# A state-space layer with an FP4 feed-forward: x transposed by DMA a step ahead, and the filter's setup divided anew between VectorE and GpSimd

**Profile.** One profiled execution on the slowest core, in us unless ns is written; L12 is line 12 of the kernel. 1 busy time (PEld: TensorE's weight loads), 2 busy tenths in 40 slices (PEclk: granted clock), 3 DMA queues, 4 the chain that ended last, 5 costly groups with the idle time before them and its releaser, 6 DMA issues.

```text
span 561.5 us, 13319 instructions
## 1 busy us (share of the span) xinstructions
PE 478.2 (85%) x4981; PEld 332.7 (59%) x4981; DVE 531.4 (95%) x685; ACT 404.7 (72%) x571; POOL 220.2 (39%) x328
## 2 busy tenths in 40 slices
PE   0003487689989999999999999999999999999996
PEld 0000444255555567777777777777777777776675
DVE  6999999899999999999999999999999999999987
ACT  6959789879888876666766666666666767666554
POOL 1399832845544541111111111133332333337770
PEclk9999859799999999999999999999999999999999
DMA  5990005152221046253535353435353544426998
GB/s 164 351 321 1 1 20 187 23 175 95 95 94 54 5 134 187 77 171 94 152 99 147 96 160 97 140 95 168 95 169 95 144 122 126 139 76 134 191 175 178
DMA packets 101956, 70.82 MB, mean 126 GB/s; under 512 B 8864, under 2 KB 101536, under 8 KB 101792
## 3 DMA queue, kind: packets, MB, share of 16 engines
q1 hardware_dynamic: 94624, 62.73, 38.0%
q0 software_dynamic: 7280, 7.34, 8.6%
HBM read 61.28 MB, written 16.12 MB: 138 GB/s over the span
## 4 chain that ended last, share of the span: by engine, by line
PE 62%; DVE 26%; issue 6%; ACT 3%; POOL 2%; DMA 0%; SPq 0%; DVEq 0%; ACTq 0%; POOLq 0%
PE ps L1356 32%; PE ps L1374 10%; PE ps L1376 5%; PE ps L1365 5%; PE ps L1389 4%; PE ps L1393 4%; DVE work L968 3%; DVE work L1052 3%; DVE work L963 2%; DVE sm L926 2%; DVE work L992 2%; PE ps L1344 2%; DVE xh L1030 2%; DVE work L1000 1%; DVE work L976 1%
## 5 line engine op out<-in xcount | busy, mean ns | idle before, releaser
L1356 PE MATMUL ps<-wgu,work 128*128 128x512 f16 (+1 forms) x1152 | 243.9, 367 | 15.2 <-DVE work L992 15.0
L1356 PEld LDWEIGHTS ps<-wgu,work 128*128 128x128 f16 x1152 | 110.2, 99 | 126.6 <-issue 14.0
L693 ACT ACTIVATE work<-ps,con 128x704 f32<-128x704 f32 x64 | 54.3, 848 | 96.4 <-PE ps L1356 96.3
L1374 PE MATMUL ps<-wdh,work 128*128 128x256 f16 x704 | 87.2, 272 | 0.3 <-ACT work L688 0.2
L688 ACT COPY work<-ps 128x1408 f16<-128x1408 f16 x64 | 84.9, 1327 | 2.8 <-PE ps L1365 2.7
L549 POOL TENSOR_TENSOR gbuf<-gbuf,xh 128x256 f32<-128x256 f32 (+1 forms) x42 | 37.8, 930 | 94.0 <-DVE work L976 86.8
L963 DVE SCALAR_TENSOR_TENSOR work<-work 128x960 f32<-128x960 bf16 (+2 forms) x67 | 72.5, 1119 | 0.3 <-ACT work L708 0.2
L949 DVE TENSOR_TENSOR work<-work,ps 128x960 f32<-128x960 f32 (+2 forms) x67 | 71.4, 1105 | 1.2
L968 DVE SCALAR_TENSOR_TENSOR work<-work 128x1920 f16<-128x1920 bf16 (+3 forms) x36 | 69.7, 1936 | 1.2
L1374 PEld LDWEIGHTS ps<-wdh,work 128*128 128x128 f16 x704 | 65.3, 98 | 7.6 <-ACT work L688 0.4
L926 DVE TENSOR_REDUCE sm<-work 128x120 f32<-128x1920 f32 (+2 forms) x33 | 68.0, 2059 | 1.3
(11 more groups left out here) (156 smaller groups left out, 685.7 us busy)
## 6 DMA issues: line engine op xcount, KB each, us to landing
work<-kpad SPq DMA_DIRECT2D x64, 512.0 KB, 3.8
gbuf<-u_rev SPq DMA_DIRECT2D x4, 2048.0 KB, 18.7
work<-L_attn_u SPq DMA_DIRECT2D x32, 256.0 KB, 3.4
out<-gbuf POOLq DMA_DIRECT2D x7, 1024.0 KB, 11.5
work<-L_attn_u SPq DMA_DIRECT2D x1, 1024.0 KB, 5.5
out<-gbuf SPq DMA_DIRECT2D x3, 256.0 KB, 3.0
work<-L_ffn_w_down SPq DMA_DIRECT2D x1, 704.0 KB, 6.6
work<-L_ffn_w_gate SPq DMA_DIRECT2D x1, 640.0 KB, 4.6
```

The lines of the kernel that those rows point to most:

```text
L1356: last = T.matmul(p_gu[:, a:b], xT[par][:, t, c, :], wgu[:, part, c % 2, a:b], start=(n == 0), stop=(n == len(todo) - 1))
L1374: T.matmul(dst, hT[t][:, c, :], wdh[:, c, :], start=(c == 0), stop=False)
```

**Starting point.**

| what | value |
|---|---|
| time before, median of 3 runs | 563.04 us (562.21 to 564.03) |
| the profiled execution's own time | 563.28 us |
| its span in the trace | 561.5 us |
| granted clock of TensorE, mean | 0.977 |
| busy: TensorE, VectorE, ScalarE, GpSimd | 478.2, 531.4, 404.7, 220.2 us |
| 309 to 363 us (54 us of the steps): TensorE, VectorE, ScalarE, GpSimd busy | 54.00, 51.97, 35.63, 9.03 us |
| the same stretch: share of the DMA engines' time | 0.45 |
| 174 to 201 us (27 us, steps before the convolution): the same four | 24.28, 26.16, 22.15, 13.69 us |
| chain that ended last, shares: TensorE, VectorE, issue, ScalarE, GpSimd | 62%, 26%, 6%, 3%, 2% |

**Reference program.**

```python
def reference(u, D, Lambda_re, Lambda_im, log_dt, W_re, W_im, w_gate, w_up, w_down):
    x = layernorm(u)                            # u: (8, 1024, 256) f32
    dt = exp(log_dt)                            # (256,)
    Lam = -exp(Lambda_re) + 1j * Lambda_im      # (64,)
    S = exp((dt[:, None] * Lam)[:, :, None] * arange(128))
    k = einsum('hn,hnl->lh', W_re + 1j * W_im, S).real      # filter, 128 taps for each of 256 columns
    s = causal_convolution(x, k) + x * D        # along the sequence
    # fp4_linear rounds both operands in blocks of 16 to the grid 0, .5, 1, 1.5, 2, 3, 4, 6 times a scale
    h = silu(fp4_linear(x, w_gate)) * fp4_linear(x, w_up)   # w_gate, w_up: (704, 256)
    g = silu(fp4_linear(h, w_down))                         # w_down: (256, 704)
    return u + s * g
```

**Modification.** There are three groups of edits. (1) From pair 1 on, x is transposed by a DMA from `xhl` to `xT`, issued by SyncE; TensorE's transposes and ScalarE's copies of x are gone but for pair 0. SyncE's loop over the steps is written out. (2) The 16 stores of the filter are issued four to a step in steps 2 to 5, not together in step 2; `a_scale` of group 15 is made whole in step 2 (before: halves in the first pass and step 3), the subtraction that makes the filter's low part stands later in GpSimd's step 1, and some weight copies stand ahead of others. (3) In the filter's setup, angle groups 0 and 1 (of 4) are subtracted on GpSimd, with MAGIC taken off by ScalarE before; groups 2 and 3 stay on VectorE, behind the reduction of the weights. GpSimd scales the weights before it adds the two products, and the second filter factor stands after two of the three weight scalings. TensorE does four weight transposes ahead of the filter's matmuls.

```diff
@@ buffers of the setup @@
+        TURNS = (2, 3, 0, 1)
+        turn_at = [kk[:, 8 * r:8 * r + 8, :] for r in TURNS[0:2]] + [
+            ps[:, 2048 * i:2048 * i + 2048].rearrange("p (r h) -> p r h", r=8) for i in range(2)]
+        angle_at = [uu[:, 8 * r:8 * r + 8, :] for r in TURNS]
@@ SyncE @@
-            for it in range(PEEL):
-                load_x(it + 3, (it + 1) % 2)
-                if it == 2:
-                    store_filter()
-                copy_input(it)
...
+            def x_transpose(p):
+
+                sp.wait_ge(x_hl, p * 2 + 2)
+                after(sp, gu_p, p * 2 - 2)
+                sp.dma_start_transpose(xT[p % 2].rearrange("p t c k -> p (t c) k"),
+                                       xhl[p % 2].rearrange("p t c -> p (t c)")).then_inc(x_td[p % 2], 16)
+
             sp.wait_ge(k_pad, 32)
...
+            for it in range(NP - 1):
+                if it < NP - 3:
+                    load_x(it + 3, (it + 1) % 2)
+                if it == 0:
+                    sp.wait_ge(k_all, 1)
+                if it == S_CONV - 1:
+                    sp.wait_ge(k_dram, 16 * 16)
+                    sp.wait_ge(w_ca, 13)
+                    load_t(0, 0)
+                x_transpose(it + 1)
+                if 2 <= it < 6:
+                    store_filter(it // 2 - 1, it % 2 * 4)
+                if it < S_CONV:
+                    copy_input(it)
+                if it == S_CONV:
+                    load_t(1, 1)
+                if it >= S_CONV:
+                    for n in range(2 * groups_before(it) + 2, min(2 * groups_before(it + 1) + 2, H // 4)):
+                        load_t(n, n % 2)
@@ GpSimd @@
+            pool.wait_ge(k_row, 3)
+            for i in range(2):
+                pool.wait_ge(k_turn, 2 * i + 2)
+                nc.gpsimd.tensor_tensor(angle_at[i], turn_at[i], angle_at[i], ALU.subtract).then_inc(k_angp, 1)
+
             pool.wait_ge(k_wt, 1)
-            pool.wait_ge(k_sin, 2)
             for m in range(2):
+                pool.wait_ge(k_sin, m + 1)
                 rows = uu[:, 16 + 8 * m:24 + 8 * m, :]
...
-            own.settle()
-            nc.gpsimd.tensor_tensor(uu[:, 16:24, :], uu[:, 16:24, :], uu[:, 24:32, :], ALU.add).then_inc(k_aw, 1)
-
             pool.wait_ge(w_blk, 1)
             for words, b0, b1 in ((w_gu, 0, 2 * nbk), (w_dn, 2 * nbk, WW // BLK)):
                 q, sc = by_block(words, b0, b1)
                 nc.gpsimd.tensor_tensor(q, q, sc, ALU.mult).then_inc(w_v, 1)
+
+            own.settle()
+            nc.gpsimd.tensor_tensor(uu[:, 16:24, :], uu[:, 16:24, :], uu[:, 24:32, :], ALU.add).then_inc(k_aw, 1)
...
+            filter_factor(0)
+            pool.wait_ge(k_af, 1)
+            weight_scale(0)
+            weight_scale(1)
+            filter_factor(1)
+            pool.wait_ge(k_af, 2)
+            weight_scale(2)
@@ ScalarE @@
-                if xt:
-                    x_copy(it + 1, 1 - par)
...
+                if i == 2:
+                    act.wait_ge(k_wt, 1)
+                nc.scalar.activation(turn_at[i], angle_at[i], ACT.Identity, bias=phi[:, 3:4]).then_inc(k_turn, 1)
+                if i < 2:
+                    act.wait_ge(k_turn, 2 * i + 1)
+                    nc.scalar.activation(turn_at[i], turn_at[i], ACT.Identity, bias=phi[:, 4:5]).then_inc(k_turn, 1)
...
-            weights_out(range(8, 11))
-            a_scale(15, 0, 2)
+            weights_out(range(8, 13))
             square(0, 1, True, False, 0)
             x_norm(3, 1)
             silu_gate(1)
-            x_copy(1, 1)
-            weights_out(range(11, 13))
             a_high(0, 2)
@@ VectorE @@
                 dve.wait_ge(x_r, p + 1)
-                after(dve, x_tp, p - 1)
+                if isinstance(p, int) and p < 3:
+                    after(dve, x_tp, p - 1)
+                else:
+                    dve.wait_ge(x_td[par], (p - 2 + par) * 8)
...
-            for i in range(4):
-
-                dve.wait_ge(k_turn, i + 1)
-                r = 8 * TURNS[i]
-                turns, angle = kk[:, r:r + 8, :], uu[:, r:r + 8, :]
-                V.scalar_tensor_tensor(angle, turns, MAGIC, angle, ALU.subtract, ALU.subtract).then_inc(k_ang, 1)
...
                 own.mark(V.tensor_reduce(wbm[:, b0:b1], words.rearrange("p (b k) -> p b k", k=BLK), AX_X, ALU.max,
                                          apply_absolute_value=True))
+            for i in range(2, 4):
+                dve.wait_ge(k_turn, i + 3)
+                V.scalar_tensor_tensor(angle_at[i], turn_at[i], MAGIC, angle_at[i], ALU.subtract, ALU.subtract
+                                       ).then_inc(k_ang, 1)
...
             def low(m):
 
+                if m == 0:
+                    dve.wait_ge(k_af, 2)
@@ TensorE @@
-                    pe.wait_ge(x_tc, first)
+                    if first == 1:
+                        pe.wait_ge(x_tc, 1)
+                    else:
+                        pe.wait_ge(x_td[par], (first - 1 + par) * 8)
...
-                if x:
-                    x_transpose(it + 1, 1 - par)
```

More of the change, by code:

```diff
@@ L169, in build @@
         k_ang = sem("k_ang")
+        k_angp = sem("k_angp")
         k_log = sem("k_log")
@@ L226, in build @@
         x_tc = sem("x_tc")
+        x_td = [sem(f"x_td{i}") for i in range(2)]
         t_in = [sem(f"t_in{i}") for i in range(2)]
@@ L299, in build @@
         lim, lre = lasting(1), lasting(1)
-        phi = lasting(4)
+        phi = lasting(5)
         mxs = lasting(1)
@@ L390, in build @@
         PEEL = 4
-        TURNS = (2, 3, 0, 1)
         FIRST = NT // 4 - 2
@@ L436, in _, with store_filter @@
             load_x(2, 0)
-            def store_filter():
+            def store_filter(part, a0):
                 sp.wait_ge(k_split, 3)
[L440 to L444, removed]
+                src = (kh, kl)[part]
+                for a in range(a0, a0 + 4):
+                    sp.dma_start(
+                        bass.AP(kpad, part * 3 * P + P - 1 + 16 * a, [[16 * 6 * P, 16], [6 * P, 16], [1, 16]]),
+                        src[a:P:FA, :].rearrange("p (g b) -> p g b", b=16)).then_inc(k_dram, 16)
             def load_t(n, par):
@@ L455, in copy_input @@
                     sp.dma_start(out[i:i + 1], u[i:i + 1]).then_inc(o_in, 16)
-            for it in range(PEEL):
-                load_x(it + 3, (it + 1) % 2)
-                if it == 2:
-                    store_filter()
-                copy_input(it)
-            for it in range(PEEL, S_CONV):
-                load_x(it + 3, (it + 1) % 2)
-                copy_input(it)
-            sp.wait_ge(k_pad, 32)
[L466 to L481, removed]
+            def x_transpose(p):
[3 more added lines that the diff above has]
+                                       xhl[p % 2].rearrange("p t c -> p (t c)")).then_inc(x_td[p % 2], 16)
+            sp.wait_ge(k_pad, 32)
+            for it in range(NP - 1):
[17 more added lines that the diff above has]
+                        load_t(n, n % 2)
             sp.wait_ge(cv_h, H // 4)
@@ L573, in _, with filter_factor @@
                                     kk[:, 16:24, :].rearrange("p r (h g) -> p r h g", g=16), ALU.mult).then_inc(k_am, 1)
-            pool.wait_ge(k_am, 1)
-            for i in range(2):
+            def filter_factor(i):
                 nc.gpsimd.tensor_tensor(fmat[:, P * i:P * i + P, :],
@@ L580, in _, with weight_scale @@
                                         ).then_inc(k_af, 1)
-            pool.wait_ge(k_af, 2)
-            for m in range(3):
+            def weight_scale(m):
                 pool.wait_ge(w_r, m + 1)
@@ L585, in _ @@
                 nc.gpsimd.tensor_tensor(q, q, sc, ALU.mult).then_inc(w_g, 1)
+            pool.wait_ge(k_am, 1)
+            filter_factor(0)
[5 more added lines that the diff above has]
+            weight_scale(2)
             nc.gpsimd.memset(sd_lo[:, :, I:RT * P], 0.0).then_inc(w_pad, 1)
@@ L632, in _ @@
                 tables(it, it < NP - 2, it >= 1)
-                if it == 1:
-                    pool.wait_ge(k_split, 2)
-                    nc.gpsimd.tensor_tensor(kl, kt, kh, ALU.subtract).then_inc(k_split, 1)
                 some_stores()
@@ L640, in _ @@
                     pool.wait_ge(hl_v, it)
+                if it == 1:
+                    pool.wait_ge(k_split, 2)
+                    nc.gpsimd.tensor_tensor(kl, kt, kh, ALU.subtract).then_inc(k_split, 1)
                 if it < S_CONV:
@@ L721, in y_copy, with step @@
                                      scale=con[:, C_CONV:C_CONV + 1]).then_inc(cv_e, 1)
-            def step(it, par, x, xt, xn, gu, ch, td, a2=False, cv=0, c0=None, td1=True, late=False, more=None):
+            def step(it, par, x, xn, gu, ch, td, a2=False, cv=0, c0=None, td1=True, late=False, more=None):
                 if td:
@@ L728, in step @@
                     a_scale(it * 2)
+                if more is not None:
+                    a_scale(more)
                 if gu:
@@ L747, in step @@
                     a_scale(it * 2)
```

(66 more changed lines are left out.)

**Effect.** The edit saved 1.7% of the run time.

The changed kernel takes 553.74 us (median of 4, 552.95 to 554.15), against 563.50 us for the kernel before in the same session. The ratio is 0.9832, 95% interval 0.9817 to 0.9847: 9.8 us less. The profiled execution took 553.86 us, with a span of 552.1 us at a mean granted clock of 0.990, where the kernel before had 0.977. That difference lies in the setup and the first steps (64 to 80 us: 0.54 before, 0.79 after); from 125 us on the granted clock is 1.00 in both, the 2.4 GHz level.

What follows compares the result with a forecast made beforehand. Bounds: waits mostly through VectorE in the setup to about 120 us, then nearly full TensorE and VectorE in the equal steps. Gains 3 + 3.5 + 2 = 8.5 us gave 554.5 us, range 548 to 568.

Steps and rivals of the forecast that it cites:

- VectorE's chain loses two of four subtractions, 4.4 us, of which 3 us come through: Setup, to about 120 us: two of VectorE's four subtractions go to GpSimd, two behind the weights' reduction; 3 us gained.
- GpSimd's scaling of the weights, forecast some 3 us earlier: Setup: scaling the weights on GpSimd goes ahead of the sum of products, so it comes about 3 us earlier.
- In the convolution's steps VectorE waits only 2.9 us of 270 for the gate, so some 3.5 us are to be had: Middle stretch: VectorE's waits for ScalarE's gate are 2.9 us of 270; 3.5 us gained over some 320 us.
- TensorE loses 0.44 us a step from start to start: Steps after the setup: TensorE loses 8 transposes, about 0.44 us from start to start.
- ScalarE's copy of 1.0 us counts only before the convolution, with its earlier high parts, 2 us: Eight steps before the convolution, ScalarE fullest: its lost copies and earlier high parts give 2 us.
- The filter's loads, behind the transposing DMAs in one queue, might come late and cost 1 to 1.5 us a step: Strongest rival: transposing DMAs delay the filter's loads, 1 to 1.5 us in 20 steps, about 575 us; slower overall 0.21.

**Why the prediction was right in its time, and where its terms missed.**

The forecast was 554.5 us, in a range of 548 to 568, and the kernel took 553.74 us. The main cause of the outcome is that TensorE lost the transposes of x in the steps with convolution: before, TensorE set the length of a pair of these steps (29.29 us), and now VectorE's own work does (28.65 us). The changed kernel with these transposes put back on TensorE, their results unread, takes 561.3 us, so they are worth 7.5 of the 9.8 us; the transposing DMAs alone take the kernel before from 563.04 to 556.4 us. Leads below are those of VectorE's large reduction, the first work of each step, over the same one of the kernel before.

**VectorE's chain loses two of four subtractions, 4.4 us, of which 3 us come through: mis-sized.** The lead was 2.5 us where the weights are rounded, since VectorE waits 1.65 us for the weights to land, and 1.0 us at the first full step. GpSimd's scaling of the weights, forecast some 3 us earlier, came 2.4 us earlier (33.96 against 36.32 us). With the filter's old setup under the rest of the change the kernel took 554.6 us, so this part is worth 0.9 us, or 1.06 us by the traces. Most of what was lost goes at one operation, the first low part of the weights: 2.75 us instead of 1.75. That GpSimd's scaling of u caused it was tried and is wrong (554.0 us, and still 2.75 us). GpSimd's last weight scaling overlaps it by 1.13 us, which would fit; this was not tried by itself, and the cause stays open.

The Trainium skill (SBUF — State Buffer, "Who interferes with whom") says that a VectorE instruction with two SBUF inputs contends with a GpSimd instruction that reads SBUF, that the shared ports are an exclusive lock, and that the order of issue decides which of the two blocks. The rows agree in kind: 1.00 us longer, with 1.13 us of overlap. In step 1 of the kernel before it is GpSimd whose operations are longer (1.14, 1.07 and 2.00 us, where the changed kernel has 0.22, 0.30 and 0.19 us).

**In the convolution's steps VectorE waits only 2.9 us of 270 for the gate, so some 3.5 us are to be had: this is the step that failed.** The runs show 6.4 us. One number of the forecast and two of the trace before would have given it. TensorE loses 0.44 us a step from start to start, and that held: a pair of steps took TensorE 29.29 us before, so 28.41 us without. VectorE's own pair can be read from its short steps, which wait for no other engine: 2 x 14.34 = 28.68 us before (28.65 measured after). The pair thus falls from 29.29 to VectorE's 28.65 us, 0.64 us, ten times. The idle time shown before one operation, 0.36 us in eight long steps, is not what a wait costs: the long step was 0.61 to 0.62 us longer than the short one, since after a wait the next operation no longer overlaps the last. With half of the transposes put back the pair took 28.85 us = 28.41 + 0.44, and the whole 556.4 us: TensorE was in front again, by 0.2 us a pair.

**ScalarE's copy of 1.0 us counts only before the convolution, with its earlier high parts, 2 us: near in size, and the place was one step.** From the first full step to the ninth the lead grew by 2.45 us, of which 2.07 us in step 1 alone. Dropping the copies did little of it: the transposing DMAs alone, which also drop ScalarE's copies, made step 1 shorter by 0.73 us but had a lead of only 0.3 us at the ninth step. The rest came with the second group of edits (the filter's stores spread over steps, ScalarE's high parts earlier), which gives 2.1 us on top of the DMAs. In the traces it is the earlier high parts: they let GpSimd make step 1's tables ahead of VectorE's roundings; that order was not run by itself. In the later steps 0.86 us of added work on ScalarE cost nothing (553.2 us).

**The filter's loads, behind the transposing DMAs in one queue, might come late and cost 1 to 1.5 us a step: this did not happen.** They land in 4.1 us instead of 3.8, and VectorE's steps with convolution are 14.31 and 14.34 us, none longer than the short step before. The 575 us that went with this rival is 1 us in each of 20 steps and lay outside the forecast's own range.

The total was closer than its terms, and that is luck: the setup was taken too high by 2 us and the steps with convolution too low by 2.9 us, two misses that nearly cancel. A further 0.75 us was given back at the end, where the span ends 3.0 us after VectorE's last operation and not 2.2, which no term of the forecast had.

**What to carry to other kernels.**

When two engines are both nearly full and steps alternate, compare what each needs for a whole period, from start to start: the period was the larger of the two, and the gain of the unloaded engine ended at the other's. Steps that wait for nothing show the other engine's floor before any change is made; the idle column understated what a wait cost here (0.36 us shown, 0.61 us lost). Work taken off a busy engine early in a setup should be followed to the first full step, since operations that now run beside others can take longer and use up the lead, as the 2.5 us here had become 1.0 us.

**What the runs showed of the hardware.**

One transposing DMA of 128x1024 f16 takes SyncE 1.28 us to issue (median; 1.23 at least), against 0.40 us for a load of u of 256 KB. It lands in 3.1 us in the steps before the convolution and in 4.8 us among the filter's loads (medians; the slowest of all 31 took 10.5 us). The DMA view of the changed kernel for 85 to 200 us (transfer, count, us to landing):

```profile
work<-work SPq DMA_TRANSPOSE x9, 3.1
```

and for 201 to 471 us:

```profile
work<-work SPq DMA_TRANSPOSE x19, 4.8
```

The run has 32,734 packets and 8.1 MB more than before for 31 of them, so about 1,056 packets of some 250 B each; the DMA engines' share rose from 0.45 to 0.58 in the stretch from 309 to 363 us. By the figure of 261 GB/s that the Trainium skill (DMA: Bandwidth & Descriptors, "Latency and other measured facts") gives for transposing DMAs with a non-contiguous middle dimension, 256 KB would move in an estimated 1.0 us; the landing time here holds the issue and the wait for completion as well, and no run here measured the rate by itself.
